# State space of a two-layer kernel: products with C in pairs of units, the skip term as a diagonal product, sums five units behind

## The edit

GpSimd multiplies two neighbouring units in one instruction of 128x1024, once both are scanned. The skip term is no longer made by VectorE: four diagonal matrices of D are built once, and TensorE multiplies the transposed input with them, four products per channel block as before. The sum of a unit moves from three steps to five steps behind, and it starts at step 10 instead of 8. The residual addition of the previous sequence moves from behind scan 4 to behind scan 7.

```diff
-    skip_out = m.sb("skip_out", [P, 2, SEQ])
+    skip_diag = m.sb("skip_diag", [P, KT, P])
...
-        def weigh(b, i):
+        def weigh_two(b, i):
...
-            pool.wait_ge(s["scan_done"], b * UN + i + 1)
-            at_least(pool, s["summed"], b * UN + i - RING + 1)
-            nc.gpsimd.tensor_tensor(out_n[:, i % RING], state[:, i % RING], c_row[:, n % 4], ALU.mult).then_inc(s["out_done"], 1)
+            pool.wait_ge(s["scan_done"], b * UN + i + 2)
+            at_least(pool, s["summed"], b * UN + i - RING + 2)
+            two = slice(i % RING, i % RING + 2)
+            nc.gpsimd.tensor_tensor(out_n[:, two], state[:, two], c_row[:, n % 4:n % 4 + 1].broadcast_to([P, 2, SEQ]),
+                                    ALU.mult).then_inc(s["out_done"], 2)
...
-                weigh(b, i)
-                if more and i in (30, 32, 34, 36):
-                    u_of(b + 1, 1 - par, (i - 30) // 2)
+                if i % 2:
+                    weigh_two(b, i - 1)
+                if more and i in (31, 33, 35, 37):
+                    u_of(b + 1, 1 - par, (i - 31) // 2)
...
+        for j in range(KT):
+            nc.vector.tensor_scalar(skip_diag[:, j], ident[:], skip[:, j:j + 1], None, ALU.mult).then_inc(s["const_set"], 1)
...
-        def skip_of(b, par, j):
-            at_least(dve, s["skip_summed"], b * KT + j - 1)
-            nc.vector.tensor_scalar(skip_out[:, j % 2], gated_h[:, par, j], skip[:, j:j + 1], None,
-                                    ALU.mult).then_inc(s["skip_done"], 1)
...
-                if i == 4 and last != 0:
+                if i == 7 and last != 0:
                     add_y(b - 1)
-                if i in (10, 11, 18, 19):
-                    skip_of(b, par, (10, 11, 18, 19).index(i))
...
-        def sum_skip(b, j):
-            pe.wait_ge(s["skip_done"], b * KT + j + 1)
+        def sum_skip(b, par, j):
             for t in range(TT):
-                last = nc.tensor.matmul(y_ps[t][:, j * P:(j + 1) * P], skip_out[:, j % 2, t * P:(t + 1) * P], ident[:],
-                                        start=False, stop=False, is_transpose=True, skip_group_check=True)
+                last = nc.tensor.matmul(y_ps[t][:, j * P:(j + 1) * P], gated_h[:, par, j, t * P:(t + 1) * P], skip_diag[:, j],
+                                        start=False, stop=False, skip_group_check=True)
...
-                if i < 3 and last != 0:
-                    sum_out(b - 1, UN - 3 + i)
-                if 8 <= i < 12:
-                    sum_out(b, 2 * (i - 8))
-                    sum_out(b, 2 * (i - 8) + 1)
-                if i >= 12:
-                    if i == 12:
-                        sum_out(b, 8)
-                    sum_out(b, i - 3)
-                if i in (13, 14, 21, 22):
-                    sum_skip(b, (13, 14, 21, 22).index(i))
+                if i < BEHIND and last != 0:
+                    sum_out(b - 1, UN - BEHIND + i)
+                if FIRST_SUM <= i < FIRST_SUM + BEHIND:
+                    sum_out(b, 2 * (i - FIRST_SUM))
+                    sum_out(b, 2 * (i - FIRST_SUM) + 1)
+                if i >= FIRST_SUM + BEHIND:
+                    sum_out(b, i - BEHIND)
+                if i in (17, 19, 21, 23):
+                    sum_skip(b, par, (i - 17) // 2)
```

More of the change, by code:

```diff
@@ L227, in state_space @@
         "scaled_done", "c_stored", "c_in0", "c_in1", "c_in2", "c_in3", "diag_done", "decay_done", "drive_full", "scan_done", "out_done",
-        "skip_done", "skip_summed", "summed", "x_added")}
+        "skip_summed", "summed", "x_added")}
     block = m.ctx.enter_context(nc.Block())
@@ L235, in state_space @@
     CONSTS = 6
-    NCONST = 4
+    NCONST = 4 + KT
+    BEHIND = 5
+    FIRST_SUM = 2 * BEHIND
     SCALED = [n for n in range(NSTATE) if n % 3]
@@ L364, in step @@
                         diag_of(b + 1, 1 - par, n + 2 - NSTATE)
-                weigh(b, i)
-                if more and i in (30, 32, 34, 36):
-                    u_of(b + 1, 1 - par, (i - 30) // 2)
-                if i == 42 and (last is None or last < BATCH - 2):
+                if i % 2:
+                    weigh_two(b, i - 1)
+                if more and i in (31, 33, 35, 37):
+                    u_of(b + 1, 1 - par, (i - 31) // 2)
+                if i == 43 and (last is None or last < BATCH - 2):
                     rstd_of(b + 2)
@@ L383, in turned_x @@
                 act.wait_ge(s["mod_copied"], f + 1)
-                at_least(act, s["skip_done"], (f - 1) * KT)
+                at_least(act, s["skip_summed"], (f - 1) * KT)
                 at_least(act, s["u_done"], (f - 1) * KT)
@@ L691, in step @@
                     front(b + 1, i)
-                if i < 3 and last != 0:
-                    sum_out(b - 1, UN - 3 + i)
-                if 8 <= i < 12:
-                    sum_out(b, 2 * (i - 8))
-                    sum_out(b, 2 * (i - 8) + 1)
-                if i >= 12:
-                    if i == 12:
-                        sum_out(b, 8)
-                    sum_out(b, i - 3)
-                if i in (13, 14, 21, 22):
-                    sum_skip(b, (13, 14, 21, 22).index(i))
+                if i < BEHIND and last != 0:
[7 more added lines that the diff above has]
+                    sum_skip(b, par, (i - 17) // 2)
         over_pairs(pe, BATCH, step)
-        for i in range(UN - 3, UN):
+        for i in range(UN - BEHIND, UN):
             sum_out(BATCH - 1, i)
```

## The program it belongs to

```python
h = _layernorm(x) * (1 + ca) + sa
dbc = einsum('bld,od->blo', h, W_in)                 # 64 ranks, 16 B, 16 C
delta_lr, Bm, Cm = split(dbc, [64, 80], axis=-1)
delta = softplus(einsum('blr,dr->bld', delta_lr, W_dt) + b_dt)
delta_A = exp(delta[..., None] * A)                  # 16 states
delta_B_x = delta[..., None] * Bm[:, :, None, :] * h[..., None]
state_t = delta_A_t * state_{t-1} + delta_B_x_t      # scan over 512 tokens
y = einsum('bldn,bln->bld', state, Cm) + h * D       # D: the skip term
x = x + ga * y
```

## Where the time went without the edit

| what | value |
|---|---|
| time, median of 3 runs | 3241.03 us (3235.91 to 3242.24) |
| the profiled execution's own time | 3241.25 us |
| its span | 3239.1 us |
| TensorE matmul busy, whole span | 2682.3 us (83%) |
| VectorE busy | 2046.0 us (63%) |
| ScalarE busy | 1648.9 us (51%) |
| GpSimd busy | 1575.8 us (49%) |
| mean granted TensorE clock | 0.921 of full speed |

### Profiler output for the unedited kernel

How to read it: one execution, slowest core, us unless ns; L and a number is a source line. 1 busy time by engine, 2 the same in 40 slices (tenths; PEclk the granted TensorE clock), 3 DMA queues, 4 the chain that set the end, 5 groups by cost and what they waited for, 6 DMA issues and landing times. The chain is left out here.

```text
span 3239.1 us, 58705 instructions
## 1 busy us (share of the span) xinstructions
PE 2682.3 (83%) x18432; PEld 2181.6 (67%) x18433; DVE 2046.0 (63%) x3347; ACT 1648.9 (51%) x4241; POOL 1575.8 (49%) x1459
## 2 busy tenths in 40 slices
PE   5388888888877925898888898699999998399877
PEld 1277777777765614777767776488888887278655
DVE  2389898898875465888878886344444444234445
ACT  0488777887853303888878888311111111133321
POOL 0289999999985623555545554211112122440143
PEclk9599999999998957999999999899999998699898
DMA  3212221122123311111111110321122221664465
GB/s 158 62 50 82 83 81 59 64 83 73 57 74 120 118 50 66 47 60 41 60 48 47 49 52 15 127 68 47 69 72 75 75 75 59 216 200 163 160 198 195
DMA packets 139010, 282.88 MB, mean 87 GB/s; under 512 B 19490, under 2 KB 21026, under 8 KB 137572
## 3 DMA queue, kind: packets, MB, share of 16 engines
q1 hardware_dynamic: 126484, 238.56, 21.9%
q0 software_dynamic: 12256, 40.90, 3.8%
HBM read 188.77 MB, written 90.64 MB: 86 GB/s over the span
## 5 line engine op out<-in xcount | busy, mean ns | idle before, releaser
L345 POOL TENSOR_TENSOR state_out<-state,c_row 128x512 f32<-128x512 f32 x512 | 656.1, 1314 | 66.6 <-DVE state L516 48.0
L516 DVE TENSOR_TENSOR_SCAN state<-decay,drive_ps 128x512 f32<-128x512 f32 x512 | 599.2, 1203 | 84.3 <-PE drive_ps L643 60.7
L1339 POOL TENSOR_TENSOR a_prob<-a_prob,a_inv 128x512 f32<-128x512 f32 x256 | 291.8, 1140 | 340.6 <-DVE a_inv L1540 339.7
L1417 ACT ACTIVATE a_prob<-a_prob,a_top 128x128 f32<-128x128 f32 x1024 | 397.3, 401 | 6.6 <-DVE a_top L1526 6.6
L430 ACT ACTIVATE decay<-delta,a_neg 128x512 f32<-128x512 f32 x512 | 355.1, 714 | 79.9 <-DVE state L516 79.3
L654 PE MATMUL y_ps<-ssm_ident,state_out 128*128 128x128 f32 x2048 | 318.6, 282 | 50.2 <-POOL state_out L345 39.6
L654 PEld LDWEIGHTS y_ps<-ssm_ident,state_out 128*128 128x128 f32 x2048 | 237.5, 144 | 109.8 <-POOL state_out L345 88.5
L424 ACT ACTIVATE u_times_b<-delta_xT,bT 128x512 f32<-128x512 f32 x320 | 227.9, 712 | 5.8 <-PE drive_ps L645 5.8
L2006 ACT CAST f_a_hi<-f_turned 128x512 fp32r<-128x512 f32 x64 | 34.4, 589 | 378.8 <-PE f_turned L2226 378.8
L645 PE MATMUL drive_ps<-ssm_ident,u_times_b 128*128 128x128 f32 x1280 | 202.1, 284 | 25.3 <-ACT u_times_b L424 13.3
L643 PE MATMUL drive_ps<-diag_b,delta_xT 128*128 128x128 f32 x1536 | 205.6, 278 | 5.9 <-DVE state L516 4.7
(11 more groups left out here) (341 smaller groups left out, 6733.4 us busy)
## 6 DMA issues: line engine op xcount, KB each, us to landing
c_row<-scratch_c_rows SPq DMA_DIRECT2D x128, 256.0 KB, 3.2
m_x<-scratch_sorted_h SPq DMA_DIRECT2D x72, 256.0 KB, 2.6
scratch_sorted_y<-m_y SPq DMA_DIRECT2D x72, 256.0 KB, 2.1
wmod_sb<-in_L_wmod SPq DMA_DIRECT2D x2, 6144.0 KB, 24.7
x_in<-in_x_rows SPq DMA_DIRECT2D x8, 1024.0 KB, 5.9
x_res<-in_x_rows SPq DMA_DIRECT2D x8, 1024.0 KB, 6.5
scratch_x<-x_res SPq DMA_DIRECT2D x8, 1024.0 KB, 5.5
b_x<-scratch_x SPq DMA_DIRECT2D x8, 1024.0 KB, 7.4
```

What stands on the lines that cost most here:

```text
L345: nc.gpsimd.tensor_tensor(out_n[:, i % RING], state[:, i % RING], c_row[:, n % 4], ALU.mult).then_inc(s["out_done"], 1)
L516: nc.vector.tensor_tensor_scan(state[:, slot], decay[:, slot], drive_ps[bank_of(i)][:], 0.0, ALU.mult, ALU.add).then_inc(s["scan_done"], 1)
L1339: nc.gpsimd.tensor_tensor(prob[:, i], prob[:, i], inv[:, i].rearrange("p (a k) -> p a k", k=1).broadcast_to([P, 4, P]), ALU.mult).then_inc ...
L1417: last = nc.scalar.activation(prob[:, i, k], prob[:, i, k], ACT.Exp, scale=-1.0, bias=top[:, i, k:k + 1], accum_out=sums[:, i, k:k + 1])
```

## A guess before measuring

The prediction bounded the kernel by its fullest engine, GpSimd, plus about 5 us of mutual waiting per sequence. It took 95.5 us per sequence from 100.3, 4.8 x 8 = 38 us saved: 3203 us, between 3178 and 3228 in 8 of 10 cases.

## Timing with the edit

Change in run time: +0.79%.

The kernel after takes 3265.42 us (median of 4, 3262.08 to 3266.11) against 3238.99 us (3235.91 to 3242.24) for the kernel before: ratio 1.0079, 95% interval 1.0062 to 1.0097. It is 26 us slower, not 36 us faster.

A forecast was written before the change was run, and what follows sets the result against it.

The forecast's parts named there:

- GpSimd: a pair should take about 2.39 us.: GpSimd's product of two units: about 2.39 us against 2 x 1.314 = 2.63 for two single ones.
- The weighing of units 8 and 9: Start of a sequence: this weighing waits for sums that start only after scan 9, about 2 us by estimate.
- The mutual waiting of the three engines: GpSimd, VectorE and TensorE, nearly equally full, wait for each other 6 to 10 us per sequence instead of 5.
- My base of 100.3 us per sequence: Steady state space of the kernel before: a sequence takes 760 / 485 x 64 = 100.3 us.
- VectorE: 5.7 us per sequence go.: VectorE loses four skip products of 1.416 us, 5.7 us per sequence.
- TensorE: same number of products.: TensorE keeps its number of products, with sums two steps later, and stays at 86.4 us per sequence.
- The 39.6 us that TensorE waited for weighted states: TensorE's wait in 7.6 sequences, which holds back drives and so scans, should shrink with sums two steps later.
- The strongest way to the other side: Pairs stay at 2.63 us, coarser hand-over and later sums stall GpSimd and scan: about 3257 us; slower by over 0.2%: 0.07.
- GpSimd's 7.6 us per sequence: GpSimd's cheaper products: 32 pairs give back up to 7.6 us per sequence.

## Review

### Why the prediction was wrong

I had forecast 3203 us (3178 to 3228) from 3241; measured were 3265.42 us beside 3238.99, ratio 1.0079. The forecast took each engine's work in a sequence of 64 units with an allowance for mutual waiting, and left out that a GpSimd product holds up VectorE instructions.

**The main cause, which the prediction left out.** While GpSimd runs a product, VectorE's normalization (SBUF to SBUF, one tensor with scalars) doesn't finish: all 24 between 200 and 900 us ended just behind the product that they met. The pair made that product 2.39 us long and tied its start to every odd scan, and the four normalizations per sequence stand behind even scans, one scan after such a start. They rose from a mean of 0.745 to 1.951 us and the small copy behind them from 0.24 to 1.5, in all 6.1 us of VectorE per sequence. The two engines fell in step, 3.91 us for two units, of which GpSimd idled 1.55. With these five instructions moved one scan later, nothing else touched, the kernel took 3231.05 us (ratio 0.9982), the median normalization 0.54 us instead of 1.75. With everything in its place but each pair made by two products of 1.30 us, it took 3246.14 us (1.0031), the mean normalization 0.82 us. So moving these five out of the products' way gave back 31 to 34 us, more than the whole slowdown of 26.

The kernel before held the sign. Its skip product, a VectorE instruction of the same shape, took 1.416 us on average, from 0.45 us undisturbed to 3.87 us behind GpSimd's products. I had read that mean as a price.

The Trainium skill, page "SBUF — State Buffer", section "Who interferes with whom", states that VectorE in its 2-port mode, which a tensor_scalar can enter, and GpSimd share a pair of ports as an exclusive lock: who issues first holds it for the whole instruction and the other blocks. The trace agrees: normalizations that started 0.90 us into a product of 2.37 us ended 0.28 us behind its end.

**"GpSimd: a pair should take about 2.39 us."** Right: 2.394 us, from longer products of a later stage. But GpSimd's share of 620 to 760 us fell from 132.76 to 114.98 us with no gain, as it waited instead: 50.6 us for sums and 49.2 us for scans from 200 to 900 us, against 11.8 and 34.2 before. GpSimd's products before, then after, in these 700 us:

```profile
L345 POOL TENSOR_TENSOR state_out<-state,c_row 128x512 f32<-128x512 f32 x442 | 568.4, 1319 | 48.5 <-DVE state L516 34.2 <-PE y_ps L654 11.8
```

```profile
L348 POOL TENSOR_TENSOR state_out<-state,c_row 128x1024 f32<-128x1024 f32 x209 | 497.8, 2396 | 116.1 <-PE y_ps L654 50.6 <-DVE state L523 49.2 <-issue 16.4
```

**The weighing of units 8 and 9, which was to wait for sums for "about 2 us by estimate".** Too small: that pair waited 4.9 to 5.5 us in each of sequences 2 to 7, where the kernel before didn't wait.

**The mutual waiting of the three engines, "6 to 10 us instead of 5" per sequence.** Too small even with most of the collision gone. With the normalizations moved, a sequence took 102.1 us and GpSimd, the fullest engine, was busy for about 90.0 of it (616.86 of 700 us), which leaves 12. The same working gives 7 for the kernel before. My base of 100.3 us per sequence was low as well: sequences 2 to 7 took 101.9 us from start to start. The 760 us that I divided also held the last sequence, which prepares no next one (85 us), and 7 us behind the last scan.

**"VectorE: 5.7 us per sequence go."** They went from its busy time, and no time was gained. In the kernel before with the skip products alone handed to TensorE, time was the same within measurement (ratio 0.9989, 0.9976 to 1.0003), and VectorE's wait for drives rose from 52.7 to 87.7 us between 200 and 900 us. I had dealt with a sequence as one average; where the skip products stood, VectorE now waited for TensorE.

**"TensorE: same number of products."** Wrong for the instructions that the chip ran. The source has four products per block in both; the chip ran 256 instructions for the 128 new ones, since each of these, not marked as a transpose, ran as two of 275 ns. A merged row of eight lasts 1.06 us, one of four turning instructions 0.60, so TensorE got about 1.8 us more per sequence. The drives made with a diagonal already ran so in the kernel before, 1.06 us for four. Later steps for these sums, on top of the moved normalizations and earlier delta * h products, took units 20 to 28 from 16.5 to 15.4 us per sequence; the kernel's ratio was then 0.9954 beside 0.9974 with the sums in their place, intervals overlapping.

**The 39.6 us that TensorE waited for weighted states "should shrink".** Right, from 34.3 to 0.4 us between 200 and 900 us. The time went to other waits: TensorE for scans before a transposed drive, 12.0 us before, 44.8 after.

**The strongest way to the other side** was told as a coarser hand-over with pairs at 2.63 us, 3257 us. The sign came out, the mechanism didn't: pairs had their lower price, and with each pair split in two instructions that still started together behind the second scan, 15 to 19 us came back. A long wait of TensorE for the delta * h products (19.7 us in seven sequences, up to 3.7 us each) looked like a second cause. With these products two units earlier the wait was gone and the kernel took 3265.44 us: VectorE then waited 15.1 instead of 6.7 us for GpSimd's reciprocal deviation, which the normalization reads. TensorE's granted clock was no second cause either: that kernel had 0.98 instead of 0.95 and the same time.

What stays open: with these normalizations moved the change is still worth only 0.2% (0.9982), or 0.3% (0.9974) with the earlier products, of the 1.2% forecast. For the skip relief the run with the skip products alone shows that it brings nothing; for GpSimd's 7.6 us per sequence I can only point to its waits for sums, largest at the start of a sequence (up to 5.5 us), and no run moved that start. In the profiled runs the stretch from first to last scan took 799.6 us before, 831.0 after and 798.7 with the normalizations moved, so even then nothing was gained among the scans. All work behind the last scan was 6.2 us shorter after than before (2280.3 against 2286.5 us), which is why the scans lost 31 us and the kernel 24; why is not shown.

### What to carry to other kernels

Before an instruction of GpSimd is made longer, list the VectorE instructions that can't run beside it, and look at which of them will stand just behind its start: their wait grows with its length, and here moving five of them by one scan turned a kernel 0.8% slower than its predecessor into one 0.2% faster. Relief of an engine counts only where that engine is the one waited for, so read it by position in the loop and not by its share of the whole. And count instructions in the trace of a similar product, not products in the source.

### What the runs showed of the hardware

- A 32-column copy of VectorE took 0.15 to 0.17 us where no product of GpSimd held it up, 1.25 us where it came 0.07 us into a 128x512 product and 1.50 us where it came 0.90 us into one of 128x1024.
- A float32 product of 128x128 by 128x128 ran as two instructions of 275 ns (1.06 us for four), the same shape marked as a transpose as one of 273 ns (0.60 us for four).
- TensorE's clock fell behind short waits. In the kernel after it turned inputs behind a wait of 2.68 us at half clock, four in 1.11 us. Its timeline:

```profile
652.53 0.66 PE L645 MATMUL drive_ps<-ssm_ident,u_times_b 128*128 128x128 f32 x4 [0.61 <-DVE state L523]
655.86 1.11 PE L626 MATMUL misc_ps<-ssm_ident,softplus_tmp 128*128 128x128 f32 x4 [2.68 <-POOL softplus_tmp L329]
656.76 1.06 PE L654 MATMUL y_ps<-ssm_ident,state_out 128*128 128x128 f32 x4
```

Four turning instructions took 0.66 us before the wait and 1.06 to 1.11 behind it. With this wait gone (the products delta * h earlier) the granted clock rose from 0.95 to 0.98 between 200 and 900 us, and the kernel's time stayed. Half clock here is the lower of the engine's two levels, 1.2 instead of 2.4 GHz.
